# Cross attention and the next batch's front in one loop, with the cross scores in halves of the keys

## What was changed

- The front of the next batch is cut into chunks that stand in tables (`FRONT_PE`, `FRONT_DVE`, `FRONT_ACT`) and run inside the cross loop of the batch before; the batch loop runs cross(b), then middle(b+1). The front uses two of the four score banks.
- Cross scores of a pair go in halves of the keys: both units' first 375 keys in two banks, then the second 375 keys in the same banks. VectorE masks both units of a half in one instruction. The ring of rows has 4 places (6 before). The units of a pair come from `cross_unit`.
- The last weighing, the row sums' inverses, the output projection and the residual of a batch stand in the next batch's middle.
- ScalarE, and no longer VectorE, copies self-attention's transposed probabilities. The heads' norms are a power on GpSimd (a Sqrt on ScalarE before).

```diff
+FRONT_PE = {0: [("turn_in", 0), ("turn_in", 1)],
+            **{2 + 2 * j + i: [("qkv", j, i)] for j in range(3 * NT) for i in range(2)},
+            **{14 + 2 * g + i: [("keys", g, i)] for g in range(4) for i in range(2)},
+            **{22 + g: [("turn_qk", g)] for g in range(3 * NT)},
+            **{28 + 2 * g + i: [("keys", 4 + g, i)] for g in range(2) for i in range(2)}}
...
+            def cross_scores(b, p, part):
+                if part == 1 or p >= 1:
+                    pe.wait_ge(cs_masked.sem, cs_masked.at(b, 2 * p + part))
+                for i in range(2):
+                    t, h = cross_unit(2 * p + i)
+                    rows = head_rows_of(h)
+                    mm = nc.tensor.matmul(bank[i][0:TT, 0:HC], q_t[rows, h // 4, t * TT:(t + 1) * TT],
+                                          k_t[rows, h // 4, part * HC:(part + 1) * HC], start=True, stop=True)
+                mm.then_inc(cs_done.sem, 1)
...
-                for p in range(NU // 2 + 2):
-                    if p < NU // 2:
-                        cross_scores(p)
-                    if p >= 2:
-                        cross_weigh(p - 2)
-                    if 1 <= p < NU // 2 + 1:
-                        for u in (2 * p - 2, 2 * p - 1):
-                            cross_turn(u)
+            def cross(b, following):                   
+                for p in range(NP + 1):
+                    if p < NP:
+                        cross_scores(b, p, 0)
                     if p >= 2:
+                        cross_weigh(b, p - 2)
+                    if p < NP:
+                        cross_scores(b, p, 1)
+                    if following is not None:
+                        front(following, 2 * p)
+                    if p >= 1:
+                        cross_turn(b, 2 * p - 2)
+                    if following is not None:
+                        front(following, 2 * p + 1)
+                    if p >= 1:
+                        cross_turn(b, 2 * p - 1)
...
-                for u in range(NU):
-                    masked(u)
-                    shifted(u)
+            def cross(b, following):
+                if following is not None:
+                    dve.wait_ge(x_loaded.sem, x_loaded.at(following, 16))
+                    norm(following, x_in, 0)
+                queries_out(b)
+                for p in range(NP + 1):
+                    for part in range(2):
+                        if p < NP:
+                            masked(b, p, part)
+                        if p >= 1:
+                            shifted(b, 2 * p - 2 + part)
+                    if following is not None:
+                        front(following, p)
...
-                for u in range(NU):
-                    cross_exp(u)
-                    if u >= 1:
-                        cross_turned(u - 1)
-                cross_turned(NU - 1)
+            def cross(b, following):
+                for p in range(NP + 1):
+                    if p >= 1:
+                        for u in (2 * p - 2, 2 * p - 1):
+                            cross_exp(b, u)
+                            if u >= 1:
+                                cross_turned(b, u - 1)
+                    if following is not None:
+                        front(following, p)
+                cross_turned(b, NU - 1)
...
+            for p in range(NP + 1):
+                front(0, p)
+            middle(0)
+            with act.Fori(0, B - 1) as b:
+                cross(b, b + 1)
+                middle(b + 1)
+            cross(B - 1, None)
```

More of the change, by code:

```diff
@@ L256, in weight, with next_inputs @@
                 sp.dma_start(dst[:], src.rearrange("(c p) n -> p c n", p=P)).then_inc(loaded, 16)
[L258 to L264, removed]
+            def next_inputs(b):
                 sp.wait_ge(xb_ready.sem, xb_ready.at(b, 1))
@@ new lines, in _ @@
+            weight(w_k, a["wk"], w_k_in)
+            sp.dma_start(ctx_t[:], batch_of(ctx_v, 0)).then_inc(ctx_loaded.sem, 16)
+            for dst, src in ((w_v, "wv"), (w_proj, "w_proj_t"), (w_q, "wq"), (w_o, "wo")):
+                weight(dst, a[src], weights_in)
+            next_inputs(0)
+            with sp.Fori(0, B - 2) as b:
+                store(b)
+                next_inputs(b + 1)
+            store(B - 2)
+            store(B - 1)
+            sp.wait_ge(x2_stored.sem, 16 * (B + 1))
@@ L280, in k_group @@
                                           ctx_t[:, kc, part * HC:(part + 1) * HC],
                                           start=(kc == 0), stop=(kc == KC - 1))
[L282 to L289, removed]
+                if i == 1:
+                    mm.then_inc(k_done.sem, 1)
@@ new lines, in turn_qk @@
+            def turn_qk(b, g):
+                t, r = g // 3, g % 3
+                pe.wait_ge(qk_scaled.sem, qk_scaled.at(b, 2 * t + min(r, 1) + 1))
+                if g < 2:
+                    pe.wait_ge(k_ready.sem, k_ready.at(b, g + 3))
+                elif g == 3:
+                    pe.wait_ge(k_turned.sem, k_turned.at(b, 1))
+                else:
+                    pe.wait_ge(q_turned.sem, q_turned.at(b, {2: 1, 4: 2, 5: 3}[g]))
+                for c in range(KC if r < 2 else 2):
+                    src = qk[:, 2 * t + r, c * P:(c + 1) * P] if r < 2 else qk[:, 2 * t + c, D:D + P]
+                    mm = nc.tensor.transpose(bank[2 + g % 2][:, c * TT:(c + 1) * TT], src, ident[0:TT, 0:TT])
+                mm.then_inc(qk_tr.sem, 1)
@@ new lines, in front, with hyp_scores @@
+            def front(b, k):
+                for stage, *part in FRONT_PE.get(k, ()):
+                    if stage == "turn_in":
+                        turn_in(b, *part)
+                    elif stage == "qkv":
+                        qkv(b, *part)
+                    elif stage == "keys":
+                        keys_group(b, *part)
+                    else:
+                        turn_qk(b, *part)
+            def hyp_scores(b, g):
+                t, hh = g // N_HYP, g % N_HYP
+                nk = (t + 1) * TT
+                if g >= N_HYP:
+                    pe.wait_ge(arg_ready.sem, arg_ready.at(b, g - N_HYP + 1))
+                for c in (KC - 1, KC):
+                    mm = nc.tensor.matmul(bank[hh][0:TT, 0:nk], q_m[:, 4 * c + hh, t * TT:(t + 1) * TT],
+                                          keys_t[:, c, 0:nk], start=(c == KC - 1), stop=(c == KC))
+                mm.then_inc(hyp_done.sem, 1)
@@ L317, in v_step @@
                     mm.then_inc(v_done.sem, 1)
[L319 to L364, removed]
@@ new lines, in self_turn, with self_weigh @@
+            def self_turn(b, u):
+                t, h = UNITS[u]
+                pe.wait_ge(p_ready.sem, p_ready.at(b, u + 1))
+                if u >= 2:
+                    pe.wait_ge(pt_ready.sem, pt_ready.at(b, u - 1))
+                for j in range(t + 1):
+                    mm = nc.tensor.transpose(ps_t[u % 2][0:TT, j * TT:(j + 1) * TT],
+                                             prob[:, u % 3, j * TT:(j + 1) * TT], ident[0:TT, 0:TT])
+                mm.then_inc(p_tr.sem, 1)
+            def self_weigh(b, u):
+                t, h = UNITS[u]
+                pe.wait_ge(pt_ready.sem, pt_ready.at(b, u + 1))
+                for j in range(t + 1):
+                    mm = nc.tensor.matmul(out_t(t, h), v_s[:, j, h * HD:(h + 1) * HD],
+                                          prob_t[0:TT, u % 2, j * TT:(j + 1) * TT], start=(j == 0), stop=(j == t))
+                mm.then_inc(pv_done.sem, 1)
@@ new lines, in cross_turn @@
+            def cross_turn(b, u):
+                pe.wait_ge(cp_ready.sem, cp_ready.at(b, u + 1))
+                for i in range(2):
+                    if u >= 1:
+                        pe.wait_ge(cpt_ready.sem, cpt_ready.at(b, 2 * u - 1 + i))
+                    for j in range(3):
+                        o = (3 * i + j) * CT
+                        mm = nc.tensor.transpose(ps_t[i][0:CT, j * TT:(j + 1) * TT], ring[:, u % NRING, o:o + CT],
+                                                 ident[0:TT, 0:TT])
+                    mm.then_inc(cp_tr.sem, 1)
@@ new lines, in cross_weigh @@
+            def cross_weigh(b, p):
+                for j in range(NC):
+                    if j % 3 == 0:
+                        pe.wait_ge(cpt_ready.sem, cpt_ready.at(b, 4 * p + 2 + j // 3 + 1))
+                    for u in (2 * p, 2 * p + 1):
+                        t, h = cross_unit(u)
+                        mm = nc.tensor.matmul(out_t(t, h), v_c[:, j, h * HD:(h + 1) * HD],
+                                              prob_t[0:CT, u % 2, j * TT:(j + 1) * TT], start=(j == 0),
+                                              stop=(j == NC - 1))
+                mm.then_inc(cpv_done.sem, 1)
@@ L366, in _, with middle @@
+            def middle(b, prev):
                 pe.wait_ge(q_turned.sem, q_turned.at(b, 2 * NT))
                 pe.wait_ge(k_turned.sem, k_turned.at(b, NT))
[L368 to L387, removed]
@@ L408, in _ @@
```

(222 more changed lines are left out.)

463 lines of the change are left out of this document (203 added, 260 removed).

## The program it belongs to

```python
qkv = x @ qkv_w.T                       # layernorm(x) goes in; 16 heads of 32
# heads 0-5: softmax of rotated q.k; 6-9: hyperbolic distance; 10-15: q, k normalised first
x = x + attn(layernorm(x)) @ proj_w.T + proj_b
q = layernorm(x) @ Wq + bq; k = ctx @ Wk + bk; v = ctx @ Wv + bv      # ctx: 8 x 750 x 512
att = (q @ k.T / sqrt(32)) * mask - 1e10 * (1 - mask)
x = x + softmax(att) @ v @ Wo + bo
x = x + experts(layernorm(x))           # top-8 keys, gather, gelu, weighted sum
```

## Baseline

| | |
|---|---|
| median of 3 runs | 3434.03 us (3426.62 to 3437.79) |
| the profiled execution, and its span | 3430.97 us, 3429.2 us |
| TensorE busy, granted clock | 2829.7 us (83%), 0.914 |
| VectorE / ScalarE / GpSimd busy | 1985.6 (58%) / 1199.0 (35%) / 1114.7 us (33%) |
| cross mask, mean of 256 (L689) | 936 ns, 239.7 us |
| cross shift, mean of 256 (L699) | 941 ns, 240.9 us |
| cross exponential, mean of 256 (L788) | 927 ns, 237.2 us |
| cross copies, mean of 512 (L796) | 444 ns, 200.1 us |

### Its profile

One profiled execution on the slowest core, in us unless ns is written; L12 is line 12 of the kernel. 1 busy time (PEld: TensorE's weight loads), 2 busy tenths in 40 slices (PEclk: granted clock), 3 DMA queues, 4 the chain that ended last, 5 costly groups with the idle time before them and its releaser, 6 DMA issues. The chain is left out here.

```text
span 3429.2 us, 41292 instructions
## 1 busy us (share of the span) xinstructions
PE 2829.7 (83%) x12584; PEld 1564.0 (46%) x12584; DVE 1985.6 (58%) x5674; ACT 1199.0 (35%) x3125; POOL 1114.7 (33%) x1100
## 2 busy tenths in 40 slices
PE   6899899898988998998989468778787878787666
PEld 3465555554654655555546234333333434333222
DVE  3564655645635646556456356667676767676644
ACT  2353344433523533444335113233233323233222
POOL 2002001011010020010110126466766676766665
PEclk9999999999999999999999679999999999998888
DMA  3000000000000000000000139698989898989898
GB/s 145 19 2 12 19 12 1 19 12 14 6 12 19 2 12 19 12 1 19 7 1 1 56 143 338 251 352 324 362 326 365 332 368 329 365 333 356 329 372 340
DMA packets 156974, 515.00 MB, mean 150 GB/s; under 512 B 16848, under 2 KB 27088, under 8 KB 156720
## 3 DMA queue, kind: packets, MB, share of 16 engines
q0 software_dynamic: 129024, 469.82, 36.4%
q1 hardware_dynamic: 24192, 36.95, 3.2%
q10 hardware_dynamic: 3504, 5.19, 0.5%
HBM read 504.56 MB, written 7.34 MB: 149 GB/s over the span
## 5 line engine op out<-in xcount | busy, mean ns | idle before, releaser
L1228 PE MATMUL e_ps_out<-e_rows,e_diag 128*128 128x512 f32 x1792 | 880.2, 642 | 286.1 <-ACT e_diag L1408 155.2
L1185 POOL DMA_INDIRECT e_rows<-in_experts,e_idx x896 | 903.9, 1009 | 479.6 <-issue 261.2
L1228 PEld LDWEIGHTS e_ps_out<-e_rows,e_diag 128*128 128x128 f32 x1792 | 361.7, 207 | 757.2 <-issue 656.3
L1346 DVE CUSTOM_DVE_ANT_0 e_rows<-e_rows,xn_all 128x512 f32<-128x512 f32 x896 | 568.6, 687 | 194.7 <-DMA e_rows<-in_experts,e_idx 148.0
L1408 ACT ACTIVATE e_diag<-ident_f,e_weight 128x128 f32<-128x128 f32 x896 | 286.3, 390 | 593.7 <-remote 219.7
L832 POOL TENSOR_TENSOR rstd<-var_eps,minus_half 112x2 f32<-112x2 f32 x16 | 11.5, 719 | 1162.6 <-DVE var_eps L518 1162.6
L689 DVE SCALAR_TENSOR_TENSOR ring<-ps_s,mask 112x750 f32<-112x750 f32 x256 | 239.7, 936 | 120.9 <-PE ps_s L447 120.9
L459 PE MATMUL ps_t<-ident,ring 112*125 112x112 f32 x1536 | 244.1, 298 | 32.9 <-ACT prob_t L796 32.9
L796 ACT COPY prob_t<-ps_t 125x336 f32<-125x336 f32 x512 | 200.1, 444 | 198.1 <-PE ps_t L459 198.1
L699 DVE CUSTOM_DVE_ANT_0 ring<-ring,mask_bias 112x750 f32<-112x750 f32 x256 | 240.9, 941 | 47.9 <-DVE ring L689 47.9
L788 ACT ACTIVATE ring<-ring,neg_max 112x750 f32<-112x750 f32 x256 | 237.2, 927 | 53.8 <-DVE neg_max L699 52.7
(11 more groups left out here) (159 smaller groups left out, 3259.5 us busy)
## 6 DMA issues: line engine op xcount, KB each, us to landing
e_rows<-in_experts,e_idx POOLq DMA_INDIRECT x896
ctx_t<-in_ctx_t SPq DMA_DIRECT2D x8, 1500.0 KB, 6.3
e_w_q<-in_ffn_wq SPq DMA_DIRECT2D x16, 256.0 KB
x_in<-in_x SPq DMA_DIRECT2D x8, 448.0 KB, 3.6
x_dram<-x ACTq DMA_DIRECT2D x8, 448.0 KB, 3.2
out<-acc SPq DMA_DIRECT2D x14, 256.0 KB
w_qkv<-in_w_qkv_t SPq DMA_DIRECT2D x1, 3072.0 KB, 21.1
acc<-x_dram SPq DMA_DIRECT2D x1, 3072.0 KB, 11.3
```

Of the source, the lines that this page charges most:

```text
L1185: pool.indirect_dma_start(rows[:, v % RING, k, :], None, table[:, :], bass.IndirectOffsetOnAxis(ap=idx[:, e:e + 1], axis=0))\
L1228: mm = nc.tensor.matmul(ps_out[t % 2][:], diag[:, HU * (v % ND) + k, :], rows[:, v % RING, k, D:], start=(s == 0 and k == 0), stop=(s == S ...
L1346: last = nc.vector.tensor_tensor_reduce(down, down, xn_all[:, t, :], 1.0, 0.0, ALU.mult, ALU.add, hidden[:, b, k:k + 1])
```

## Expected

Attention was taken as bounded by chains between engines, with cross pairs in series at 10.5 to 10.75 us. Seven batches at +36 (250) and the last at +88 made +340, so 3780 us, range 3680 to 3880.

## Measured

Slower: a run takes 21.5% more time than it did.

The changed kernel took 4171.49 us (median of 9 runs, 4162.49 to 4195.45), against 3434.16 for the kernel before beside it: a ratio of 1.2152, 95% interval 1.2126 to 1.2178. It is 737 us slower.

What follows compares the result with a forecast made beforehand.

Steps and rivals of the forecast that it cites:

- The chain itself: Cross loop pair: mask, shift, exponential, copy, weighing and second scores all in series, 10.3 us, with hand-overs 10.5.
- the price of TensorE's work in that sum: Cross loop pair: half the scores 0.97 us each with hand-over, weighing 1.3, turn about 0.75.
- the front's transposes of q and k: Cross loop: no separate term; the front's matmuls after the second scores lengthen some pairs by about 0.5 us, to 10.75.
- +36: Per batch, us: cross loop about 167 against 142, plus some 11 for moved work less copies' gain; seven times, 250.
- the stretch of before from the first cross mask to the next hyperbolic scores: Kernel before, per batch: 16 pairs of 4.75 us plus 66.2 us, put at 142 us.
- +88: Last batch, with no front to hide: 164 us against 76.
- what was moved into it: Tail leftovers, output projection in the self-attention loop and a norm ahead of the queries: some 11 us per batch.
- strongest way to the other side: Cross loop: copies arrive before the weighing, TensorE bounds pairs at 4.5 plus about 2.6 us, 3400 us; chance of faster 0.05.

## Afterwards

### Why the direction was right and the size was not

**The main cause is a chain across three engines that one order on ScalarE closes.** In the changed cross loop ScalarE copies the turned head 2p-3 only behind the exponential of head 2p-2; that exponential waits for a shift which VectorE does behind the first mask of pair p; and TensorE weighs pair p-2 behind that copy and ahead of pair p's second scores. So a pair is one series of half scores, mask, shift, exponential, copy, weighing, then half scores, mask, shift, exponential, copy, turn, and with a piece of the next batch's front in it it took 14.2 us, where a pair took 4.75 before. With the copy alone put ahead of the exponential, a pair took 7.49 us with TensorE busy throughout, and the kernel 3528.05 us, a ratio to the kernel before of 1.0324 instead of 1.2152: 85% of the loss. This includes what the clock loses in the waits of that series (below).

**The chain itself was read rightly from the code and the rows.** The forecast listed this series and put it at 10.5 us without the front's matmuls and 10.75 with them; it left out only the copy between the last exponential and the last turn, some 0.5 us. Two runs added work of no use to TensorE's wait ahead of the weighing. With 10 matmuls of 128 rows by 176 columns there, nine pairs ran at a clock of 1.00 and took 11.4 us on average. With 28 transposes of 64 rows by 64 columns most pairs were at the lower clock for part or all of their length, but one that ran at 1.00 took 10.50 us, TensorE's wait for ScalarE included. So at full clock the series was sized to within 6%.

**The step that failed is the price of TensorE's work in that sum.** Its durations (1.34 for a weighing, 0.89 for half the scores) came from a pair of the kernel before that ran at a granted clock of 1.00. The same sum left TensorE without work for over 3 us in each pair, and with this wait in it the changed kernel shows a lower clock: 0.73 on average in pairs with the front, 0.50 throughout in pairs without, so 1.2 of 2.4 GHz. There the weighing takes 2.45, half the scores 1.59, a chunk of projections up to 3.75 in place of some 1.9. The 10 wide matmuls in the wait gave back 2.8 us of a pair (14.21 to 11.39) although they are added work, and the kernel took 3979.88 us, a ratio of 1.1652. The Trainium skill, page "TensorE: Matmul & The Clock Gate", part 1 on the clock gate, says that the array runs at half its clock when it has been idle. The level agrees with the 0.50 in the last batch's pairs; idle it was there only in part, for TensorE is shown busy in 17.20 of their 27.39 us.

The kernel before had shown it already: its output projection, which followed a wait in the tail, ran partly at the lower clock. Busy time and granted clock of that stretch, and the groups of the output projection and of the self projection from 400 to 1640 us, by form, of the kernel before:

```profile
483.50:492.40 8.90, 8.24 (x16) 3.28 (x17) 1.83 (x3) 0.00 (x0) 0.00 (x0) 0.81 0.01 4
```

```profile
L302 PE MATMUL ps_o<-w_o,act_t 128*112 128x512 f32 x80 | 44.1, 715 | 7.1 <-DVE act_t L548 7.1
L302 PE MATMUL ps_o<-w_proj,act_t 128*112 128x512 f32 x80 | 35.6, 598 | 7.1 <-DVE act_t L548 7.1
```

The same matmul takes 715 ns in one place and 598 in the other.

**A second term was too small: the front's transposes of q and k.** The forecast gave every pair with a piece of the front 10.75 us. The three pairs that hold these transposes took 14.8 us each, and the pair behind them 14.1: 14.6 on average, and 14.7 with the 10 matmuls in the waits. Two banks serve the transposes, and TensorE waits there until another engine has emptied one, here for ScalarE:

```profile
994.72 0.60 PE L381 MATMUL ps_s<-ident,qk 112*128 112x112 f32 x2 [4.53 <-ACT q_m L917]
```

With ScalarE's copy moved ahead of the exponential these three pairs still took 10.9 us where the others took 7.49. The clock in the four pairs was 0.74 with the 10 matmuls too, so how much of their length is the clock and how much these waits is not shown.

**How the miss adds up.** The time came out 391 us above the 3780 forecast. Per batch the forecast said +36 and the trace says +83; of the 47 between, 9 x (14.21 - 10.75) = 31 are for the clock, chiefly, and 4 x (14.6 - 10.75) = 15 for the pairs with transposes and the one behind them. The part between the fronts gave 5 more than was put for it, and the ends of the cross loop 3; against these stand 7, because the forecast put the stretch of before from the first cross mask to the next hyperbolic scores at 142 us where the trace has 149. Seven batches make 329, and the first batch's front 6. For the last batch the forecast said +88 and the trace says +143: 14 pairs at 13.7 instead of 10.5 are 45 of these 55, and the self-attention part of that batch, not counted, another 15 (101.4 us against 86.2); the ends came out 5 below the forecast.

**The other parts came out near their terms.** The part of a batch between the fronts, from its first hyperbolic scores to its first cross mask, grew by 16 us, where 11 had been put for what was moved into it. ScalarE's copies in self-attention are not what grew it: with them back on VectorE it still took 100.0 us against 102.2, and the kernel 4132.00 us.

**The way to a faster kernel was named, but it isn't one.** The forecast's strongest way to the other side was a loop in which the copies come in time and TensorE bounds the pair at 4.5 + 2.6 us, for 3400 us. With the copies moved ahead a pair took 7.49 us, close to that, and a batch 237.3 us against 235.5: nothing is won per batch. The last batch, whose cross loop has no front to take in, took 10.4 us a pair instead of 4.75, at a clock of 0.50 and with the second half of the keys still in series from mask to turn; it took 278 us against 183, which is 95 of the 110 us that the kernel still lost. Why the part between the fronts costs 14 us still, with self-attention's copies on VectorE, was not tested.

### What to carry to other kernels

When two loops are woven together, write down for one round which instruction each engine's queue has ahead of the one that the next engine waits for; an exponential queued ahead of a ready copy cost this kernel 18% of the time of before. Where a forecast leaves TensorE waiting for some microseconds in every round, take the price of its work behind the wait from rows at the lower clock, not from rows of a full loop. Look for such rows in the kernel before: one operation with two means is the sign.

### What was not expected of the hardware

- Work in the wait doesn't always keep the clock up. With 28 transposes of 64 rows by 64 columns in each pair's wait, the last batch's pairs stayed at a granted clock of 0.50 and the weighing at 2.45 us, although the transposes were shown as 3.25 us of busy time that filled the wait but for 0.28 us. In one pair with the front the same transposes, 1.95 us there, went with a clock of 1.00 and a weighing of 1.34. With 10 matmuls of 128 rows by 176 columns nine pairs with the front were at 1.00; in the last batch these matmuls ran 4.64 us, the clock was 0.75 on average and the weighing took 1.34, and a pair was no shorter than without them, 13.7 us. What makes the difference was not tested.
- A power on GpSimd over 112 x 40 values took 6.77 us, where one over 112 x 2 took 0.72, as the profile shows them. VectorE waited for it once, 6.9 us in the first batch's front, where no cross loop runs beside it.
